# Reordering the first and last cross-attention head, its loads, the norms and the tables of a one-core Perceiver, Mamba and expert layer

## The edit

The loads of the first head are split and put in another order; the value weights get a tile that isn't overlaid by others, and their load waits for the last subtraction that reads them instead of for the output product, while the cast into the working copy takes over that wait. In the loop of loads, the value weights come before the query weights. GpSimd subtracts in pieces of 512 elements. The table set with both Ln and Exp is loaded by hand at three places, and the router's sigmoid is made from Exp. The split of a transposed norm is done in halves, and small matmuls wait for the unsplit tile only.

```diff
@@ loads
             load(xt[:], x, L["x"])
-            load(row[:], rows.to_broadcast([P, ROWS]), L["row"])
-            load(qk_sb[:], qk[0], L["qk"])
+            load(qk_sb[:, 0:QW], qk[0, :, 0:QW], L["q0"])
+            load(qk_sb[:, QW:QKW], qk[0, :, QW:QKW], L["qk"])
+            load(cT[:, 0], ctxT[:, 0], L["cT0"])
             load(mask8[:].rearrange("p b s -> p (b s)"), mask.to_broadcast([P, B * S2]), L["mask"])
-            load(cT[:, 0], ctxT[:, 0], L["cT0"])
...
             with sp.Fori(1, XKV - 1) as j:
+                sp.wait_ge(LO["vo"], j)
+                load(vo_sb[:], vo[bass.ds(j, 1)].rearrange("a p n -> p (a n)"), L["vo"])
                 sp.wait_ge(qp_ready, j + 1)
                 load(qk_sb[:], qk[bass.ds(j + 1, 1)].rearrange("a p n -> p (a n)"), L["qk"])
-                sp.wait_ge(wo_done, j)
-                load(vo_sb[:], vo[bass.ds(j, 1)].rearrange("a p n -> p (a n)"), L["vo"])
-            sp.wait_ge(wo_done, XKV - 1)
+            sp.wait_ge(LO["vo"], XKV - 1)
             load(vo_sb[:], vo[XKV - 1], L["vo"])
@@ GpSimd
             for b in range(B):
-                pool.wait_ge(H["cx"], b + 1)
-                nc.gpsimd.tensor_tensor(cxl[:, b], cx[:, b], cxh[:, b].bitcast(F32), ALU.subtract).then_inc(LO["cx"], 1)
+                for q in range(4):
+                    pool.wait_ge(H["cx"], 1 + b * (1 + q // 2))
+                    part = slice(q * 2, q * 2 + 2)
+                    nc.gpsimd.tensor_tensor(cxl[:, b, part], cx[:, b, part], cxh[:, b, part].bitcast(F32),
+                                            ALU.subtract).then_inc(LO["cx"], 1)
...
@@ TensorE, x_head
                 x_score(j, 1)
                 if prev:
                     x_value(j - 1)
-                else:
-                    keep_warm(3, PS[:, 7, :])
-                    x_probT(j, 0)
-                    keep_warm(9, PS[:, 7, :])
                 if nxt:
                     pe.wait_ge(s_max, j * 2 + 1)
                     x_q(j + 1)
+                if not prev:
+                    keep_warm(3, PS[:, 7, :])
+                x_probT(j, 0)
...
             to_features(PS[:, 7, :], nrm, norm_ready, 2)
-            keep_warm(11, PS[:, 1, :])
-            pe.wait_ge(nT_ready, 4)
+            keep_warm(4, PS[:, 1, :])
+            pe.wait_ge(nT_full, 1)
@@ ScalarE
             def vo_high(j):
                 act.wait_ge(L["vo"], j * 16 + 16)
+                if not isinstance(j, int) or j:
+                    act.wait_ge(wo_done, j)
                 nc.scalar.copy(voh[:], vo_sb[:]).then_inc(H["vo"], 1)
...
-            root(1, rs[:, 0:1], var2[:, 0:1])
+            nc.scalar.preload_act_table_set("natural_log_exp_and_others")
+            act.wait_ge(s_pool, 8)
+            root(1, rs[:, 0:1], moments[:, 1:2], bias=epsc[:, 1:2])
...
-            root(2, rs[:, 0:2], var2[:])
+            root(2, rs[:, 1:2], moments[:, 1:2], scale=1.0 + MIX_EPS, bias=epsc[:, 2:3])
+            root(None, rs[:, 0:1], moments[:, 1:2], bias=epsc[:, 1:2])
...
@@ VectorE, copy_nT
-                V.tensor_copy(nTh[:], nT[:]).then_inc(nT_ready, 1)
-                dve.wait_ge(nT_ready, 2 * n - 1)
-                V.tensor_tensor(nTl[:], nT[:], nTh[:].bitcast(F32), ALU.subtract).then_inc(nT_ready, 1)
+                for half in range(2):
+                    k = slice(half * 2, half * 2 + 2)
+                    V.tensor_copy(nTh[:, k], src[:, k]).then_inc(nT_ready, 1)
+                    dve.wait_ge(nT_ready, 4 * n - 3 + 2 * half)
+                    V.tensor_tensor(nTl[:, k], src[:, k], nTh[:, k].bitcast(F32), ALU.subtract).then_inc(nT_ready, 1)
@@ VectorE, x_head of the first head
                     x_max(j, 0)
+                    qk_low(j + 1)
                     x_max(j, 1)
-                    qk_low(j + 1)
```

More of the change, by code:

```diff
@@ L47 @@
 HIGHS = 4
-QKW, VOW = KD * 2 * XD + DC, KC * XD + 2 * D
+QW = KD * 2 * XD
+QKW, VOW = QW + DC, KC * XD + 2 * D
 MASKED = -1.0e30
@@ L54 @@
 IN_ORDER = (2, 3, 0, 1)
+IN_HIGHS = [(k, half) for half in (1, 0) for k in IN_ORDER]
 C_IN, C_W1 = 0, KD
@@ L150, in build @@
         log_ = sb("log_", [P, 2])
+        log2 = sb("log2", [P, 1])
         rs = sb("rs", [P, 4])
@@ L153, in build @@
         bnst = sb("bnst", [P, 6])
-        epsc = sb("epsc", [P, 2])
+        epsc = sb("epsc", [P, 3])
         cw = sb("cw", [P, E2 + 1])
@@ L240, in build @@
         x_ma, x_mb = PS[:, 7, 0:256], PS[:, 7, 256:512]
-        L = {n: sem("ld_" + n) for n in ("x", "qk", "vo", "mask", "cT0", "cT1", "cx0", "cx1", "vec", "row", "rope", "out")}
+        L = {n: sem("ld_" + n) for n in ("x", "q0", "qk", "vo", "mask", "cT0", "cT1", "cx0", "cx1", "vec", "row", "rope", "out")}
         ring_loaded = [sem(f"ring_loaded{i}") for i in range(SLOTS)]
@@ L247, in build @@
         lo_ready = sem("lo_ready")
-        H = {n: sem("hi_" + n) for n in ("qk", "vo", "cT", "cx", "qT", "qp", "pT", "coT", "oT", "hT", "aT", "kT", "in",
+        H = {n: sem("hi_" + n) for n in ("q0", "qk", "vo", "cT", "cx", "qT", "qp", "pT", "coT", "oT", "hT", "aT", "kT", "in",
                                          "v", "aq", "ap")}
-        LO = {n: sem("lo_" + n) for n in ("qk", "vo", "cT", "cx", "v", "in", "in1")}
+        LO = {n: sem("lo_" + n) for n in ("q0", "qk", "vo", "cT", "cx", "v", "in", "in1")}
         s_out = sem("s_out")
@@ L258, in build @@
         nT_ready = sem("nT_ready")
+        nT_full = sem("nT_full")
         var_ready = sem("var_ready")
@@ L312, in _ @@
             load(vo_sb[:], vo[0], L["vo"])
+            sp.wait_ge(qp_ready, 1)
+            load(qk_sb[:], qk[1], L["qk"])
+            load(row[:], rows.to_broadcast([P, ROWS]), L["row"])
             load(vec[:], vecs, L["vec"])
             load(rp[:], rope, L["rope"])
-            sp.wait_ge(qp_ready, 1)
-            load(qk_sb[:], qk[1], L["qk"])
             stream = [in_w[k] for k in range(KD)]
@@ L382, in _ @@
             nc.gpsimd.memset(epsc[:, 1:2], FFN_EPS).then_inc(s_pool, 1)
-            pool.wait_ge(s_pool, 7)
+            nc.gpsimd.memset(epsc[:, 2:3], MIX_EPS * LN_EPS).then_inc(s_pool, 1)
+            pool.wait_ge(s_pool, 8)
             def select(m, cmp, fill, base, pattern, mul):
@@ L400, in _ @@
             for b in range(B):
-                pool.wait_ge(H["cx"], b + 1)
-                nc.gpsimd.tensor_tensor(cxl[:, b], cx[:, b], cxh[:, b].bitcast(F32), ALU.subtract).then_inc(LO["cx"], 1)
-            for n, k in enumerate(IN_ORDER[:3]):
+                for q in range(4):
[3 more added lines that the diff above has]
+                                            ALU.subtract).then_inc(LO["cx"], 1)
+            for n, (k, half) in enumerate(IN_HIGHS[:6]):
                 pool.wait_ge(H["in"], n + 1)
-                nc.gpsimd.tensor_tensor(ring_low[:, C_IN + k, :], ring[:, C_IN + k, :], high[:, k, :].bitcast(F32),
-                                        ALU.subtract).then_inc(LO["in"], 1)
+                for q in range(2):
+                    part = slice(half * DI + q * 512, half * DI + (q + 1) * 512)
+                    nc.gpsimd.tensor_tensor(ring_low[:, C_IN + k, part], ring[:, C_IN + k, part],
+                                            high[:, k, part].bitcast(F32), ALU.subtract).then_inc(LO["in"], 1)
         @block.tensor
@@ L441, in x_q @@
             def x_q(j):
-                pe.wait_ge(LO["qk"], j + 1)
+                if isinstance(j, int) and j == 0:
+                    pe.wait_ge(LO["q0"], 1)
+                else:
+                    pe.wait_ge(LO["qk"], j + 1)
                 for k in range(KD):
+                    if isinstance(j, int) and j == 0 and k % 2 == 0:
+                        pe.wait_ge(nT_ready, 2 + k)
                     w = qkh[:, k * 256:(k + 1) * 256], qkl[:, k * 256:(k + 1) * 256]
@@ L457, in x_qproj @@
                 pe.wait_ge(qT_copied, j + 1)
+                if isinstance(j, int) and j == 0:
+                    pe.wait_ge(LO["qk"], 1)
                 for kc in range(KC):
@@ L528, in x_head @@
                 else:
-                    pe.wait_ge(LO["cT"], 2)
+                    pe.wait_ge(LO["cT"], 3)
                 x_score(j, 1)
@@ L545, in x_head @@
                 if not prev:
-                    pe.wait_ge(LO["cx"], 1)
+                    keep_warm(4, PS[:, 2, :])
+                    pe.wait_ge(LO["cx"], 4)
                 x_mix(j, 0, 0)
@@ L552, in x_head @@
                 if not prev:
-                    pe.wait_ge(LO["cx"], 2)
+                    pe.wait_ge(LO["cx"], 8)
                 x_mix(j, 1, 0)
+                if not nxt:
+                    x_coT(j, 0)
                 x_mix(j, 1, 1)
-                x_coT(j, 0)
+                if nxt:
+                    x_coT(j, 0)
             pe.wait_ge(s_const, 4)
-            keep_warm(10, PS[:, 5, :])
-            to_features(PS[:, 1, :], nrm, norm_ready, 1)
+            keep_warm(3, PS[:, 5, :])
+            to_features(PS[:, 6, :], nrm, norm_ready, 1)
             mm(ACC, ident[:], xt[:], start=True, stop=False, skip_group_check=True)
```

(192 more changed lines are left out.)

44 lines of the change are left out of this document (12 added, 32 removed).

## What the kernel has to compute

```
h = layernorm(x + xattn(layernorm(x), ctx))       # 16 query heads, 8 key/value heads, 1024 context rows, D = 512
h = h + mamba2(rmsnorm(h)), then + moe(rmsnorm)   # 8 dense-evaluated experts, width 2048; same shape of norms
h = layernorm(h)
h = h + attention(rmsnorm(h))                     # 32 heads, 4 key/value heads, rotary
out = h + experts(rmsnorm(h))                     # 32 experts of width 256, top 8, sigmoid router, and a shared one
```

## Baseline

| quantity | value |
|---|---|
| median time | 667.42 us |
| span of the profiled execution | 666.0 us |
| TensorE busy (matmul) | 645.6 us, 97% |
| VectorE busy | 534.3 us, 80% |
| ScalarE busy | 443.6 us, 67% |
| GpSimd busy | 27.4 us, 4% |
| busy TensorE, 0 to 18, 18 to 36, 36 to 48, 48 to 146 us | 13.28, 13.45, 12.00, 97.99 us |
| granted clock in these | 1.00, 0.85, 0.94, 1.00 |
| DMA in the first 18 us | 320 GB/s, some 420 in most of 5 to 30 us |
| `qk_sb` and `vo_sb`, issue to landing | 3.9 us each |

### One profiled run, no edit

How to read it: one execution, slowest core, us unless ns; L and a number is a source line. 1 busy time by engine, 2 the same in 40 slices (tenths; PEclk the granted TensorE clock), 3 DMA queues, 4 the chain that set the end, 5 groups by cost and what they waited for, 6 DMA issues and landing times.

```text
span 666.0 us, 9815 instructions
## 1 busy us (share of the span) xinstructions
PE 645.6 (97%) x3436; PEld 531.8 (80%) x3436; DVE 534.3 (80%) x740; ACT 443.6 (67%) x554; POOL 27.4 (4%) x22
## 2 busy tenths in 40 slices
PE   7799999999999999999999999999999999999997
PEld 6689999988867788888888887887774788888885
DVE  5756666665688799999999997998856899999996
ACT  4635554545569488888888886565537777787773
POOL 2500000001600000000000000000000000000000
PEclk9989999999999999999999999999999999999999
DMA  8912222111716399999999998645743599999990
GB/s 313 376 40 79 79 79 79 54 64 41 324 56 253 121 344 354 339 358 353 345 352 340 367 344 309 248 174 190 253 158 127 210 347 360 357 361 358 364 345 23
DMA packets 25942, 160.52 MB, mean 241 GB/s; under 512 B 3009, under 2 KB 3137, under 8 KB 9921
## 3 DMA queue, kind: packets, MB, share of 16 engines
q1 hardware_dynamic: 25920, 160.24, 64.7%
HBM read 159.97 MB, written 0.26 MB: 241 GB/s over the span
## 4 chain that ended last, share of the span: by engine, by line
PE 84%; DVE 8%; ACT 4%; issue 3%; DMA 2%; SPq 0%; DVEq 0%; ACTq 0%
PE PS L417 23%; PE PS L419 23%; PE PS L418 23%; PE PS L820 4%; PE PS L724 2%; PE PS L481 2%; PE PS L438 2%; DMA cT<-in_ctxT 1%; DVE ring_low L1236 1%; PE PS L674 1%; PE PS L872 1%; DVE qkl L1236 1%; DVE cTl L1236 1%; DMA vo_sb<-in_vo 1%; ACT high L973 1%
## 5 line engine op out<-in xcount | busy, mean ns | idle before, releaser
L1236 DVE TENSOR_TENSOR ring_low<-ring,high 128x2048 fp32r<-128x2048 f32 (+1 forms) x141 | 286.5, 2034 | 3.5 <-ACT high L917 3.4
L917 ACT CAST high<-ring 128x2048 fp32r<-128x2048 f32 (+1 forms) x140 | 238.2, 1708 | 6.2 <-PE PS L419 6.2
L417 PE MATMUL PS<-high,nTl 128*128 128x512 f32 x316 | 131.2, 415 | 1.4 <-DVE ring_low L1236 1.2
L419 PE MATMUL PS<-ring_low,nTh 128*128 128x512 f32 x316 | 124.3, 393 | 0.0
L418 PE MATMUL PS<-high,nTh 128*128 128x512 f32 x316 | 123.4, 391 | 0.0
L417 PE MATMUL PS<-high,hTl 128*128 128x512 f32 x188 | 74.4, 396 | 1.9 <-DVE hTl L1236 1.9
L418 PE MATMUL PS<-high,hTh 128*128 128x512 f32 x188 | 74.3, 395 | 0.0
L419 PE MATMUL PS<-ring_low,hTh 128*128 128x512 f32 x188 | 74.0, 393 | 0.0
L419 PEld LDWEIGHTS PS<-ring_low,nTh 128*128 128x128 f32 x316 | 59.3, 188 | 13.3
L417 PEld LDWEIGHTS PS<-high,nTl 128*128 128x128 f32 x316 | 59.4, 188 | 13.1 <-DVE ring_low L1236 1.5
L418 PEld LDWEIGHTS PS<-high,nTh 128*128 128x128 f32 x316 | 59.6, 189 | 11.0 <-issue 0.7
(11 more groups left out here) (268 smaller groups left out, 1066.7 us busy)
## 6 DMA issues: line engine op xcount, KB each, us to landing
ring<-in_w SPq DMA_DIRECT2D x64, 1024.0 KB, 4.8
ring<-in_gu SPq DMA_DIRECT2D x33, 1024.0 KB, 6.8
ring<-in_dn SPq DMA_DIRECT2D x33, 512.0 KB, 6.6
ring<-in_wq SPq DMA_DIRECT2D x8, 1024.0 KB, 4.8
ring<-in_wo SPq DMA_DIRECT2D x8, 1024.0 KB, 4.8
qk_sb<-in_qk SPq DMA_DIRECT2D x8, 640.0 KB, 3.9
vo_sb<-in_vo SPq DMA_DIRECT2D x8, 640.0 KB, 3.9
ring<-in_in_w SPq DMA_DIRECT2D x4, 1024.0 KB, 12.5
```

The source lines that it names most:

```text
L417: mm(dst, sl, mh, start=start, stop=False, **kw)
L419: return mm(dst, sh, ml, start=False, stop=stop, **kw)
L917: nc.scalar.copy(high[:, c % HIGHS, 0:n], ring[:, c % SLOTS, 0:n]).then_inc(hi_ready, 1)
L1236: return V.tensor_tensor(dst, src, hi.bitcast(F32), ALU.subtract)
```

## Expected

The prediction took TensorE to bound the middle cross-attention heads, with little slack on the path feeding it. 667.4 + 27 (stalls) + 8 (clock) - 15.5 (gains) = 686.9, rounded down to 685 us, range 672 to 699.

## On the chip

The edit cost 4.2% of the run time.

The changed kernel takes 695.63 us (median of 4 runs, 694.80 to 695.98) against 667.27 us: ratio 1.0424, 95% interval 1.0409 to 1.0439. It is 28.4 us slower; the profiled executions span 694.0 and 666.0 us, 28.0 us apart. The forecast was 685 us, within 672 to 699.

A forecast was written before the change was run, and what follows sets the result against it.

The forecast's parts named there:

- The path: Six looped heads: query weights, issued behind the value weights, come late; TensorE stalls about 4.5 us a head, 27 us.
- The wait's two parts: Looped heads: query load leaves 3.5 us later, 640 KB ahead cost 1.5 us more; less slack, about 4.5 us a head.
- The half clock: Looped heads: if some new stalls lower TensorE's clock as the first head's 3.81 us stall did, 8 us more.
- The first head: Subtraction in pieces, earlier transposes and loads, one table load less bring the second head forward by 9 us.
- Behind the loop: After the last head: first small matmul comes 4 us earlier; the later norms give about 2.5 us.
- The rounding down: Whole kernel: the sum of 686.9 us was lowered to 685, since the clock term was the least certain.
- The way to a faster kernel: Looped heads: loads overlap, stall 2 us a head, clock holds; 12 us lost against 15.5 won, 664 us; chance of faster 0.10.

## Afterwards

### Why the prediction was right in direction and cause, and where its terms were off

**The main cause.** The changed kernel is 28 us slower because its loop of loads puts the next head's query weights behind the value weights, and both behind the value weights' subtraction. With only the order of these two loads put back (query weights as soon as their projection is done) the kernel took 654.89 us instead of 695.63 (before: 667.89). With only this order put into the kernel of before (and the value weights' own tile and waits that go with it) it took 708.46 us. So the order costs some 41 us, and the rest of the change gains 13. Of the 41 us, 28.4 are TensorE waiting and 12.6 are its matmuls at half clock behind the waits.

**The path was read rightly.** The forecast was that the next head's query weights come late and hold up TensorE in each of the six looped heads. It followed the late load through ScalarE's cast, VectorE's subtraction and the maxima to the low part of the transposed mix, which TensorE needed only 0.3 us after it was made. The trace shows this very wait, six times: 28.4 us, forecast 27 (4.5 us a head, measured 4.7). The row to look at was not a busy time but a slack: TensorE was idle for 0.01 us in 108, and still the chain that fed it was 0.3 us from making it wait.

**The wait's two parts.** The forecast put it together of 3.5 us of later start and 1.5 us for the 640 KB of value weights ahead, less the slack; with the slack of 0.3 us that is 4.7 us, as measured, and the forecast wrote 4.5. With both loads still behind the subtraction but the query weights first, TensorE waited 19.7 us in the loop instead of 28.4: 3.3 us a head for the start, with the slack taken off, and 1.5 for the transfer. Both hold.

**The half clock was too small a term.** Forecast 8 us "if some of the new stalls lower the clock likewise"; measured 12.6. The loop's busy time of TensorE rose from 107.99 to 120.64 us for the same work, and the granted clock of the stretch fell from 1.00 to 0.90: behind each wait of 4.7 us the engine ran for a while at the lower of its two levels, 1.2 instead of 2.4 GHz, and matmuls of 256 columns took 0.41 instead of 0.28 us. With 4.6 us of small matmuls put into each wait of the changed kernel, the clock stayed at 1.00, the loop took 138.1 us instead of 149.0, and the kernel 685.33 us instead of 695.63. The Trainium skill, page "TensorE: Matmul & The Clock Gate", Part 1, tells of these two levels, with the lower one for an array that has been idle; the rows here agree: 0.41 us behind a wait, 0.28 us behind the filling.

**The first head was too large a term.** Forecast was a gain of 9 us, measured 5.8 (the second head's first transposes start at 37.86 instead of 43.68 us). VectorE's subtraction beside GpSimd fell from 5.8 to 2.35 us, not to the usual 1.49. But the second head's query weights, issued at 14.75 us behind the context and the value weights, took 6.2 us to land, TensorE waited 2.85 us for them, and it ran on at 0.41 us a matmul. So this wait shrank by 1 us only, from 3.81 us. TensorE's idle time up to the second head did not fall at all (9.3 us before, 9.4 after); what fell is its busy time, from 34.4 to 28.4 us, and 5.2 us of that are small matmuls that only fill waits (80 before, 46 after). Which of the edits made these waits shorter, and what fewer small matmuls alone would have brought, was not tried. Why the subtraction beside a GpSimd pass is long, the Trainium skill, page "GPSIMD Engine Reference", section "Key points", says in this way: the two engines share SBUF interfaces, and VectorE's instructions with two SBUF inputs meet GpSimd there. The trace agrees: 5.83 us beside GpSimd's two passes of 2048 elements, 2.34 beside pieces of 512, 1.49 alone, while the maxima, with one input in PSUM, took 1.22 us beside it as without it. No run changed the pieces alone.

**Behind the loop** the forecast was a gain of 4 us up to the first small matmul after the last head, and 2.5 us in the later norms; measured 7.1 in all. That matmul came 3.7 us earlier, counted from the last head; at the Mamba layer's output product it is 4.5 us, at attention's 5.6, and 7.1 at the end. Here too TensorE's idle time stayed (11.2 and 11.1 us), and its busy time fell by 7.1 us. Which of the edits (one table load less, the unsplit tile, the halves) brings how much of it was not tried.

**The sum.** The forecast was 667.4 + 27 + 8 - 15.5 = 686.9, rounded down to 685, against 666.0 + 28.4 + 12.5 - 5.8 - 7.1 = 694.0 in the profile (12.5 is what the loop's 40.9 us leave for the clock beside the wait). Of the 10.6 us between 685 and 695.6 the clock is 4.5, the first head 3.2, the rounding 1.9 and the wait 1.4; the gain behind the loop takes 0.6 back, and 0.2 are the difference between profile and median. The rounding down, since the clock term was the least certain, was the step to leave out: the one stall of such length between matmuls in the profile before (3.81 us, in the first head) had been followed by the half clock, and no row spoke for waits of 4.5 us being spared. The way to a faster kernel, that the loads overlap so well that the wait is 2 us a head, did not happen: with the value weights ahead of them the query weights made TensorE wait 1.5 us a head longer than with the two loads the other way round.

### What to carry to other kernels

In a queue of loads with a fixed order, as this kernel's, each load stands behind all waits ahead of it: here that made 19.7 of the 28.4 us. Before two loads in a loop change places, compare what each waits for and which of them is needed first, and find in the timeline how long ahead of its use the last consumer in that chain is done. A stage in which TensorE never idles may have 0.3 us of slack. Where a wait is long enough to lower the clock, count the slower matmuls behind it too: here they added 12.6 us to 28.4. And where waits are filled with small matmuls, a shorter wait shows as less busy time and not as less idle time: outside the loop the gain was 12.9 us, and the idle time stayed within 0.2.

### What the runs showed of the hardware that was not expected

- Shorter waits spared the clock in part of the executions only. With the query weights first behind the same wait, TensorE stood 3.3 us a head instead of 4.7. In the profiled execution (686.72 us) its busy time in the loop was 120.25 us (from 38 to 178 us, granted clock 0.90), no less than the 120.64 us with the longer waits, for 107.99 us at full clock. That execution and another (686.15 us) have a mean granted clock of 0.977 over the span, the other two (679.92 and 679.18 us) 0.990 and 0.987; with the longer waits all four have 0.975 to 0.978. What decides it is open.
- Two loads of 640 KB were issued 0.5 to 0.6 us apart. The query weights were there 3.9 us after their issue where they came first, and 5.7 us after the first load's issue where they came second. The Trainium skill, page "DMA: Bandwidth & Descriptors", section "Anatomy of one DMA", gives a DMA that GpSimd issues about 2 us of fixed cost and the rest by bytes at 436 GB/s, an estimate of 3.5 us for one load and 5.0 us for two. The loads here are issued by SyncE and not by GpSimd: they came 0.4 and 0.7 us after these estimates, with a step of 1.8 us between them against 1.5.
- Work that computes nothing made the changed kernel 10.3 us faster: with 20 small matmuls in each wait it took 685.33 us instead of 695.63. With 40, which outlasted the wait, it took 707.92 us.
